# Cross attention: project the queries per batch and score over 64 dimensions, in place of folding the query weights into the keys

## What was changed

`fold_keys` and its copies go. In their place each batch projects its queries (`project_q`, 16 matmuls in four groups of 512 PSUM columns, each copied to `qT` by ScalarE). A score is a product over a head's 64 dimensions in a tile of 64 rows by 32 columns with 77 moving columns, 32 matmuls a step. The scores of the two row groups go to different PSUM banks, so the first index of `ps_s` and `prob` is now the head's parity, and the transposed probabilities are laid out to match. All batches share one body; VectorE takes the statistics and the normalisation of the next batch earlier.

```diff
-        xT = sb("xT", [P, 2, KD, T])
+        xT = sb("xT", [P, KD, T])
+        qT = sb("qT", [P, MT, T])
-        xk = sb("xk", [P, 2, KD, H, S])
-        pT = sb("pT", [P, KB, HQ, T])
+        pT = sb("pT", [P, KB, 2, 2 * U, 2, G])
...
-            def fold_keys(n, banks):
-                k, g = STEPS[n]
-                for i, m in enumerate(GROUPS[g]):
-                    for c in range(2):
-                        rows = slice(c * HD, (c + 1) * HD)
-                        last = nc.tensor.matmul(ps_m[:, banks[c], i * 2 * S:(i + 1) * 2 * S], wqT[rows, m, k * P:(k + 1) * P],
-                                                kT[rows, m].rearrange("p b s -> p (b s)"), start=True, stop=True)
-                last.then_inc(xk_done, 1)
+            def project_q(n, bank):
+                for i in range(2):
+                    m = 2 * n + i
+                    for k in range(KD):
+                        last = nc.tensor.matmul(ps_m[:, bank, i * T:(i + 1) * T], wq[:, k, m * P:(m + 1) * P], xT[:, k],
+                                                start=k == 0, stop=k == KD - 1)
+                last.then_inc(q_done, 1)
...
             def scores(u, par):
+
+                pe.sem_inc(pe_seen)
                 for g in range(2):
-                    for k in range(KD):
+                    for r in range(2):
+                        col = (2 * g + r) * S
                         for q in range(Q):
-                            last = nc.tensor.matmul(
-                                ps_s[u % 2][q * G:(q + 1) * G, g, 0:HQ * S], xT[:, par, k, (2 * u + g) * G:(2 * u + g + 1) * G],
-                                xk[:, par, k].rearrange("p (r q c) s -> p q r (c s)", r=2, q=Q)[:, q],
-                                start=k == 0, stop=k == KD - 1)
+                            for c in range(2):
+                                rows = slice(c * HD, (c + 1) * HD)
+                                last = nc.tensor.matmul(ps_s[u % 2][q * G:(q + 1) * G, c, col:col + S],
+                                                        qT[rows, r * Q + q, (2 * u + g) * G:(2 * u + g + 1) * G],
+                                                        kT[rows, r * Q + q, par], start=True, stop=True)
                 last.then_inc(s_done, 1)
...
-                                                        pT[rows, kb, 2 * r + c], start=kb == 0, stop=kb == KB - 1)
+                                                        pT[rows, kb, c, :, r], start=kb == 0, stop=kb == KB - 1)
...
+            def project_queries(b, keys):
+                pe.wait_ge(xT_ready, b + 1)
+                for n in range(NQ):
+                    if n >= 2:
+                        pe.wait_ge(q_ready, b * NQ + (n - 1))
+                    elif keys is not None:
+                        pe.wait_ge(k_ready, keys * 3 + 2 + n)
+                    project_q(n, 2 + n % 2)
+
+            def body(b, par, prev=True, keys=None, more=True):
                 nb = b + 1
                 pe.wait_ge(sub_ready, b * U + 1)
+                scores(2, par)
                 pe.wait_ge(sub_ready, b * U + 2)
+                scores(3, par)
                 if prev:
                     project_out(b - 1, 0, 0)
                     project_out(b - 1, 1, 1)
                 if more:
+                    transpose_x(nb, 2)
+                    if keys is not None:
+                        project_keys(keys)
+                    project_queries(nb, keys)
+                    project_values(nb, prev)
+                    pe.wait_ge(sub_ready, b * U + 3)
+                    pe.wait_ge(q_ready, nb * NQ + NQ)
+                    scores(0, 1 - par)
+                    pe.wait_ge(sub_ready, b * U + 4)
+                    scores(1, 1 - par)
                     pe.wait_ge(v_ready, nb * 2 + 2)
                 else:
                     pe.wait_ge(res_ready, b * 2)
+                values(b, par)
...
+            def copy_q(b):
+                for n in range(NQ):
+                    act.wait_ge(q_done, b * NQ + (n + 1))
+                    nc.scalar.activation(qT[:, 2 * n:2 * n + 2].rearrange("p m t -> p (m t)"), ps_m[:, 2 + n % 2], ACT.Copy)\
+                        .then_inc(q_ready, 1)
...
-            def body(b, j=None, first=False, more=True):
+            def body(b, first=False, more=True):
                 nb = b + 1
+                if more:
+                    norm_stats(nb)
                 normalise(b, 0, first)
                 normalise(b, 1, first)
-                shift(b, 2)
-                if more:
-                    norm_stats(nb)
-                shift(b, 3)
                 if more:
                     norm_apply(nb)
+                shift(b, 2)
+                shift(b, 3)
                 normalise(b, 2, first)
```

More of the change, by code:

```diff
@@ L231, in cross_attention_weights @@
 def cross_attention_weights(nc, ctx, inner):
-    shapes = {"wqT": [P, inner // P, D], "wk": [P, inner], "wv": [P, inner], "wo": [P, inner // P, D], "bo": [P, D]}
+    shapes = {"wq": [P, KD, inner], "wk": [P, inner], "wv": [P, inner], "wo": [P, inner // P, D], "bo": [P, D]}
     w = {k: ctx.enter_context(nc.sbuf_tensor("B_" + k, shape, F32)) for k, shape in shapes.items()}
@@ L237, in load_cross_attention_weights @@
 def load_cross_attention_weights(sp, w, w_loaded, i):
-    sp.dma_start(w["wqT"][:], i["L0_xattn_WqT"].rearrange("(m p) n -> p m n", p=P)).then_inc(w_loaded, 16)
+    sp.dma_start(w["wq"][:], i["L0_xattn_Wq"].rearrange("(k p) n -> p k n", p=P)).then_inc(w_loaded, 16)
     sp.dma_start(w["wk"][:], i["L0_xattn_Wk"]).then_inc(w_loaded, 16)
@@ L258, in cross_attention @@
     GROUPS = [range(0, 3), range(3, 6), range(6, 8)]
-    STEPS = [(k, g) for k in range(KD) for g in range(3)]
-    NA = len(STEPS)
+    NQ = MT // 2
     with ExitStack() as ctx:
@@ L266, in psum @@
             return ctx.enter_context(nc.psum_tensor("B_" + name, shape, F32))
-        wqT, wk, wv, wo, bo = (w[k] for k in ("wqT", "wk", "wv", "wo", "bo"))
+        wq, wk, wv, wo, bo = (w[k] for k in ("wq", "wk", "wv", "wo", "bo"))
         st = sb("st", [P, NT, 6])
@@ L293, in cross_attention @@
             sem, "stats stats_seen aggr var_eps rstd_ready xn_ready resid_ready ctxk_ready ctxv_ready pads_ready seen".split())
[L294 to L300, removed]
+        s_done, av_done, q_done, k_done, v_done, xT_done, w_done = map(
+            sem, "s_done av_done q_done k_done v_done xT_done w_done".split())
+        exp_ready, pT_ready, oT_ready, q_ready, k_ready, v_ready, xT_ready = map(
+            sem, "exp_ready pT_ready oT_ready q_ready k_ready v_ready xT_ready".split())
+        max_ready, sub_ready, sum_ready, inv_ready, prob_ready, res_ready, pe_seen = map(
+            sem, "max_ready sub_ready sum_ready inv_ready prob_ready res_ready pe_seen".split())
         block = ctx.enter_context(nc.Block())
@@ L415, in project_out, with project_values, project_keys @@
                 last.then_inc(w_done, 1)
-            def nothing():
-                pass
-            def even(b, j, prev, more):
+            def project_values(b, prev):
+                pe.wait_ge(ctxv_ready, b + 1)
+                if prev:
+                    pe.wait_ge(res_ready, b * 2 - 3)
+                project_v(0, 0, 0, False)
+                project_v(1, 0, HQ * HD, True)
+                if prev:
+                    pe.wait_ge(res_ready, b * 2 - 2)
+                project_v(2, 1, 0, True)
+            def project_keys(j):
+                pe.wait_ge(ctxk_ready, j + 1)
+                project_k(0, 3)
+                pe.wait_ge(xT_ready, j * 2 + 1)
+                project_k(1, 2)
+                pe.wait_ge(k_ready, j * 3 + 1)
+                project_k(2, 3)
+            def project_queries(b, keys):
[7 more added lines that the diff above has]
+            def body(b, par, prev=True, keys=None, more=True):
                 nb = b + 1
                 pe.wait_ge(sub_ready, b * U + 1)
-                scores(2, 0)
+                scores(2, par)
                 pe.wait_ge(sub_ready, b * U + 2)
-                scores(3, 0)
+                scores(3, par)
                 if prev:
@@ L428, in even @@
                     project_out(b - 1, 1, 1)
-                transpose_x(nb, 2)
                 if more:
[L431 to L445, removed]
-                if more:
[L447 to L471, removed]
-                    pe.wait_ge(v_ready, nb * 2 + 2)
[L473 to L481, removed]
@@ L482, in odd @@
                 else:
                     pe.wait_ge(res_ready, b * 2)
-                values(b, 1)
+                values(b, par)
             pe.wait_ge(w_loaded, 80)
@@ L492, in _ @@
             pe.wait_ge(xT_ready, 1)
-            for n in range(NA):
+            for n in range(NQ):
                 if n >= 2:
[L495 to L500, removed]
+                    pe.wait_ge(q_ready, n - 1)
+                project_q(n, 2 + n % 2)
+            project_values(0, False)
+            pe.wait_ge(q_ready, NQ)
```

(91 more changed lines are left out.)

## The program it belongs to

```python
x = _layernorm(x + _L0_attn_ref(x, ...))
x = _layernorm(x + _L0_xattn_ref(x, ctx_512, Wq, Wk, Wv, Wo, bo))   # this stage
x = _layernorm(x + _L0_ffn_ref(x, ...))
...
def _L0_xattn_ref(q, kv, Wq, Wk, Wv, Wo, bo):
    qh = (q @ Wq).reshape(B, N, 16, 64).transpose(0, 2, 1, 3)
    kh = (kv @ Wk).reshape(B, M, 16, 64).transpose(0, 2, 1, 3)
    vh = (kv @ Wv).reshape(B, M, 16, 64).transpose(0, 2, 1, 3)
    scores = jnp.einsum('bhnd,bhmd->bhnm', qh, kh) * 64 ** (-0.5)
    attn = jax.nn.softmax(scores, axis=-1)
    out = jnp.einsum('bhnm,bhmd->bhnd', attn, vh)
    return out.transpose(0, 2, 1, 3).reshape(B, N, 1024) @ Wo + bo
```

## Baseline

| | |
|---|---|
| median of 3 runs | 2427.8 us (2425.32 to 2429.23) |
| profiled execution, span | 2425.3 us |
| TensorE matmul busy, whole span | 2234.6 us (92%) |
| VectorE busy | 1467.1 us (60%) |
| ScalarE busy | 1124.4 us (46%) |
| score matmuls (L392) | first at 133.0 us, last at 907.6 us |

### Its profile

How to read it: one execution, slowest core, us unless ns; L and a number is a source line. 1 busy time by engine, 2 the same in 40 slices (tenths; PEclk the granted TensorE clock), 3 DMA queues, 4 the chain that set the end, 5 groups by cost and what they waited for, 6 DMA issues and landing times. The chain is left out here.

```text
span 2425.3 us, 54273 instructions
## 1 busy us (share of the span) xinstructions
PE 2234.6 (92%) x20392; PEld 1513.6 (62%) x20392; DVE 1467.1 (60%) x3301; ACT 1124.4 (46%) x2397; POOL 900.6 (37%) x1263
## 2 busy tenths in 40 slices
PE   8989999999999997989999999999999699659996
PEld 6656666666666665556666666666666477536664
DVE  2367888788888884735555555555555378652221
ACT  3333333333333331256666666666666278712221
POOL 2111111111111100026656666665665377732442
PEclk9999999999999998989999999999999799869998
DMA  4200000000000001300000000000000023232330
GB/s 147 73 2 2 0 0 0 0 0 0 0 0 0 0 1 49 99 14 0 0 0 0 0 0 0 0 0 0 0 0 1 1 69 101 91 101 93 104 106 24
DMA packets 53288, 65.34 MB, mean 27 GB/s; under 512 B 6257, under 2 KB 46150, under 8 KB 53240
## 3 DMA queue, kind: packets, MB, share of 16 engines
q1 hardware_dynamic: 50168, 56.60, 7.4%
q0 software_dynamic: 3072, 8.07, 1.1%
HBM read 44.01 MB, written 20.97 MB: 27 GB/s over the span
## 5 line engine op out<-in xcount | busy, mean ns | idle before, releaser
L392 PE MATMUL B_ps_s<-B_xk,B_xT 128*32 128x308 f32 x4096 | 278.1, 423 | 9.2 <-DVE B_xk L658 9.2
L1556 DVE TENSOR_TENSOR D_att<-D_ps_s,D_dexp 128x1024 f32<-128x1024 f32 x128 | 156.8, 1225 | 191.9 <-PE D_ps_s L1225 153.5
L1126 POOL TENSOR_SCALAR_AFFINE_SELECT D_att<-D_att 128x1024 f32<-128x1024 f32 x128 | 140.2, 1095 | 263.7 <-DVE D_att L1556 263.7
L413 PE MATMUL B_ps_m<-B_wo,B_oT 128*128 128x256 f32 x1024 | 233.6, 384 | 2.1 <-ACT B_oT L551 2.1
L392 PEld LDWEIGHTS B_ps_s<-B_xk,B_xT 128*32 128x32 f32 x4096 | 129.5, 109 | 142.4 <-issue 13.1
L413 PEld LDWEIGHTS B_ps_m<-B_wo,B_oT 128*128 128x128 f32 x1024 | 190.7, 190 | 39.8 <-issue 12.8
L519 ACT ACTIVATE B_prob<-B_prob 128x616 f32<-128x616 f32 x128 | 92.9, 725 | 241.8 <-DVE B_prob L630 241.8
L308 POOL TENSOR_TENSOR B_veps<-B_mv,eps 128x2 f32<-128x2 f32 x32 | 6.3, 196 | 508.6 <-DVE B_mv L612 508.6
L1134 POOL TENSOR_TENSOR D_orms<-D_oms,D_half 128x32 f32<-128x32 f32 x32 | 174.0, 5437 | 2.7
L1225 PE MATMUL D_ps_s<-D_q2T,D_kT 32*128 32x256 f32 x1024 | 146.7, 402 | 0.0
L1374 ACT ACTIVATE D_dexp<-D_ps_e 128x1024 f32<-128x1024 f32 x128 | 131.7, 1029 | 14.9 <-PE D_ps_e L1217 14.6
(11 more groups left out here) (315 smaller groups left out, 4864.9 us busy)
## 6 DMA issues: line engine op xcount, KB each, us to landing
res<-in_x SPq DMA_DIRECT2D x16, 512.0 KB, 3.5
x_d<-res SPq DMA_DIRECT2D x8, 1024.0 KB, 4.5
wi<-in_L_ffn_wi SPq DMA_DIRECT2D x8, 1024.0 KB, 5.0
wo<-in_L_ffn_wo SPq DMA_DIRECT2D x8, 1024.0 KB, 7.5
out<-E_fin SPq DMA_DIRECT2D x7, 1024.0 KB, 7.1
C_wgu<-in_L_ffn_gate_up SPq DMA_DIRECT2D x8, 512.0 KB, 3.6
C_wdn<-in_L_ffn_down_proj SPq DMA_DIRECT2D x8, 256.0 KB, 2.8
B_wqT<-in_L_xattn_WqT SPq DMA_DIRECT2D x1, 1024.0 KB, 11.0
```

The lines of the kernel that those rows point to most:

```text
L392: last = nc.tensor.matmul(ps_s[u % 2][q * G:(q + 1) * G, g, 0:HQ * S], xT[:, par, k, (2 * u + g) * G:(2 * u + g + 1) * G], xk[:, par, k].r ...
L413: last = nc.tensor.matmul(ps_m[:, bank, 0:D], oT[:, m, t * P:(t + 1) * P], wo[:, m], start=m == 0, stop=m == MT - 1)
L1126: nc.gpsimd.affine_select(out=att[:, n % 2], in_=att[:, n % 2], compare_op=ALU.is_ge, fill=0.0, base=0, pattern=[[0, HT], [1, P]], channel ...
L1556: nc.vector.tensor_tensor(att[:, n % 2].rearrange("p h i -> p (h i)"), ps_s[:].rearrange("p a n -> p (a n)"), dexp[:, n % 2], ALU.mult).th ...
```

## Timing with the edit

Change in run time: +2.0%.

The changed kernel takes 2479.9 us (2469.58 to 2481.43), the kernel before 2428.45 us beside it: ratio 1.0205, 95% interval 1.0185 to 1.0225, 51 us slower. Nearly all of it lies in the cross attention. From 133 us to the end of its last output projection the stage took 800.5 us before (to 933.5) and takes 851.9 us after (to 984.9), 51.4 of the 54.0 us by which the profiled spans differ.

What follows compares the result with a forecast made beforehand. TensorE was taken to bound the cross attention; per batch, removed scores and fold against added query projection and small-tile scores summed to about +0.8 us, times 32 = +25 us, giving 2453 us, range 2412 to 2505.

Steps and rivals of the forecast that it cites:

- a sum of TensorE's work per batch: Cross attention: 24.1 us a batch, minus scores 8.7 and fold 2.8, plus query projection 7.3, plus new scores some 4.8.
- twice as many: Scores in 64x32 tiles with 77 columns: a quarter of the streaming, twice the matmuls, each with its own weight load.
- Its step from that sum to the time: Cross attention: TensorE, busy 638.0 of 650 us, sets the pace, so time over 32 batches follows its work per batch.
- 18 to 20 ns a record: Scores: 256 small-tile records a batch, some 4.8 us; from 30 ns at 256 columns, 40 ns at 128, halved by two row groups.
- strongest way to the other side: Scores: eight small tiles truly overlap at 13 ns a record, 3.4 us; the batch loses 0.5 us, kernel near 2413 us.
- 19.9 us without scores: TensorE's batch without scores, 24.1 - 8.7 - 2.8 + 7.3; new scores must cost under about 4.2 us to break even.
- the old 24.1: Per-batch figure before the change, in us, from which the forecast takes off old scores and fold and adds the query projection.
- a wait behind a copy: Half the scores run behind the copy of the values' result, 1.94 us; very short scores would wait there.
- The query projection costs what the output projection did: Added query projection: 16 matmuls, 128x128 weights against 256 columns, the output projection's form, so +7.3 us a batch.
- VectorE kept slack: Cross attention: VectorE, at 20.4 us a batch, keeps a little slack and loses only two copies a pair.

## Afterwards

### Why the prediction was right in direction and wrong in its reason

**The main cause.** The kernel is 51 us slower because TensorE ran out of instructions in the cross attention. Idle time that no engine ended rose in this stage from 3.7 to 50.3 us, and behind the longer gaps the granted clock fell (0.73 over ten microseconds) and an output projection took 9.10 us in place of 7.17. Halving TensorE's loop body from two batches to one, with identical matmuls and waits (in a variant that keeps the first keys for all batches), took the kernel from 2521.2 to 2393.2 us. The other way round, doubling the loop body of the kernel before cost 41 us with nothing else changed. So runs that change the loop alone show the cause; for the changed kernel with all its keys, the size of the loss is worked out below.

**What the change is worth without it.** The variant with the one-batch loop took 2393.2 us without 36.4 us of key projection (busy time of these matmuls in the changed kernel, where they were still there). Adding that gives 2430 us, or about 2423 us if the key projection hides 7 us of the wait for the input's copy, as the changed kernel's waits there (15.3 against 22.3 us) let one estimate. By this estimate the change without its instruction gaps is worth nothing to 6 us against 2428, and the gaps with what they drag along cost it 50 to 57 us. The full kernel with one batch a turn was not built: its keys are projected every second batch.

**The step that failed.** The prediction put the time at a sum of TensorE's work per batch and named a slowdown of 25 us, half of the 51 measured. It counted 256 score matmul records a batch as twice as many, but asked only what each costs to run. Its step from that sum to the time held that TensorE always has its next instruction, so the wait for instructions stood at nothing, without a reason. It measured some 47 us, with 25 us of slower matmuls beside it. Before, the loop's 1296 records a turn (matmuls and weight loads) moved 4 instruction packets of 16 KB between 200 and 850 us; after, 1808 records a turn moved 54. A packet holds about 255 records, so the two bodies are some 5 and 7 packets long. The new tiles starved even without a jump: with TensorE's loop written out the changed kernel took 2459.4 us, with some 47 us of short gaps, while the old long matmuls written out took 2431.0 us and had no gap but that of the last batch.

The Trainium skill, page "Runtime: NRT & Kernel Launch", section "Instruction fetch mechanics", says that TensorE's instruction memory is a first-in, first-out store of 128 KiB, refilled in blocks of 16 KiB, and that a jump whose target lies outside the current window of two blocks waits until the target is fetched. The trace agrees on the block (1.52 MB in 93 packets) and on a wait at a jump: the kernel before with a doubled body waits 3.9 to 4.5 us once a turn. It does not agree with a window of two blocks: the kernel before jumps back over some five packets every turn and waited at none of these jumps, with 4 packets moved in 650 us. Nor does the size of 128 KiB, eight such blocks, tell what stays: the variant with the first keys kept and two batches a turn has 1776 records, some seven packets, and moved 102. The same section of the Trainium skill calls the cost of passing from one block to the next mostly hidden; that held for the old long matmuls written out (2431.0 us), but not for the new tiles (2459.4). In these points the measurement decides.

**The term that was mis-sized.** Small tiles were priced at 18 to 20 ns a record, 4.8 us of scores a batch, from rows of other tiles with 128 and 256 columns. Undisturbed they run at 12.3 ns, 128 records in 1.57 us; over the whole kernel, with one batch a turn, they took 108.7 us, 13.3 ns a record or 3.4 us a batch. This is the case that the prediction named as its strongest way to the other side, a finish near 2413 us. (The sum itself is not fully itemised: 19.9 us without scores and 4.8 of scores are 0.6 us over the old 24.1, not 0.8. The other 0.2 us has no term of its own; the prediction names a wait behind a copy but puts no price on it.) So the forecast of "slower" came from a term that was too dear, and the real loss from one that was not in the sum. That the signs agree is luck.

**The sum as it came out**, from 133 us to the end of the stage: work on TensorE 770.6 to about 744 us, taking the scores, values and output projection at their times with one batch a turn, so -26; those three groups ran 25 us longer in the changed kernel than there (243.1, 101.4 and 112.8 against 229.7, 93.8 and 108.7), in part at a lower clock; idle that no engine ended +47; other waits 26 to 32 us, +6. That makes +51 to +52, the measured 51.4 of the stage.

**What was right.** The query projection costs what the output projection did, 232.5 against 233.6 us. VectorE kept slack (470.3 of 650 us busy). Fast scores do wait for the copy of the values' result: 14.4 us in the variant with one batch a turn, where the kernel before had 2.1.

**What stays open.** The variant with the first keys kept has a 2% shorter two-batch body (1776 records) than the changed kernel, yet moved more packets (102 against 54) and starved more (116 against 50 us). The traces show how: the variant has long gaps at every jump back, about 57 us apart, the changed kernel only at every second one, 106 us apart. Which blocks of a nearly fitting loop are kept from turn to turn was not settled; neither was the exact length that still fits, which lies between 1296 and 1776 records by these runs.

### What to carry to other kernels

When a change splits matmuls into smaller tiles, count the instructions of the loop turn too, and how many follow each other in one burst: a faster matmul in a loop body that no longer stays on the engine can lose more than it gains. Idle time before TensorE that no engine ended, gaps inside a row of matmuls without waits, and instruction packets in a steady stretch are the three marks of it in these traces. Before judging the arithmetic of such a change, shorten the loop's body and measure again.

### What the runs showed of the hardware

- Loop bodies of 888 and 1296 records (matmuls and weight loads) moved 3 and 4 instruction packets in 650 us, one of 1776 moved 102: the shorter bodies were hardly brought again from turn to turn, the longer one was.
- Writing a loop out cost next to nothing with long matmuls (+2.8 us with 67 packets), but bursts of small ones starved in it: 352 matmul records with their weight loads in 6 us ran ahead of the supply (some 47 us of gaps with 89 packets).
- Records of 64x32 tiles with 77 columns, eight tiles side by side, follow each other at 12.3 ns, against 68 ns for 128x32 tiles with 308 columns (278.1 us over 4096).
- A gap can cost twice: after 4.42 us without instructions the next two score steps took 6.81 us in place of 4.36, at a granted clock of 0.66 over ten microseconds.
